# TensorE's queue in attention with fewer waits, and the convolution stage's channels on VectorE alone

### What is the reference?

```python
def tok(x, ...):                       # x: (8, 64, 64, 64)
    y = relu(bn(einsum('oc,bchw->bohw', conv1_w, x) + conv1_b))
    wdyn = einsum('ok,bkhw->bohw', conv2_w, y) + conv2_b       # 9 taps for every pixel
    out = einsum('bckhw,bkhw->bchw', unfold3x3(x), wdyn)
    return out.reshape(b, h * w, c)

def attn(x, ...):                      # 4096 tokens, 8 heads of 8
    density = (std(x) + grad(x)) * 0.5
    high_info = density > mean(density) + 0.5 * std(density)
    mask = where((abs(i - j) < 16) | high_info[j], 0, -1e10)
    return softmax(q @ k.T * scale + mask) @ v @ w_proj + b_proj

h = tok(x); h = h + attn(layernorm(h)); h = h + mixture_of_experts(layernorm(h))
```

### Which lines change?

In `conv_norm` the split at channel 46 goes: VectorE convolves, centres and scales all 64 channels, and GpSimd keeps only the sum `hb`. The clearing of `xs` is split by row offset instead of by channel. In `attend` the three semaphores of GpSimd's copies become one, `s_stage`, counted in the order of the copies (six per iteration). TensorE waits once for two scores whose banks come free together, computes the next wait's value between two waits by one addition to the last, and has no `settle` in the loop. The four matmuls of a maxima block alternate between the two halves of the rows. At the end of a unit the order is changed somewhat: both scores of the last pair come after both parts of the products with the first values.

```diff
-    CD = 46
...
-                convolve(nc.vector, st, p, 0, CD, s_conv_v)
+                convolve(nc.vector, st, p, 0, C, s_conv_v)
...
-                convolve(nc.gpsimd, st, p, CD, C, s_conv_p)
...
-            def maxima_keys(e, staged, m, slot):
-                if m % 2 == 0:
-                    pe.wait_ge(s_km, staged * 2 + (PRIME + m // 2 + 1))
-                pe.wait_ge(s_mr, e + (PRIME - 1))
-                settle(pe)
...
+            def maxima(g, m, slot, entries=1):
                 j = m // 2
                 for i in range(2):
                     sub = 2 * (m % 2) + i
+                    for hh in range(2):
+                        last = mm(ps_m[:, slot, hh, ITER * i:ITER * i + ITER],
+                                  qm[half(hh), g, j, 128 * sub:128 * sub + 128], km[half(hh), j, :],
+                                  start=True, stop=True)
+                last.then_inc(s_mx, entries)
...
-                def score(it, p, hh, banks, freed):
+                def score(p, hh, banks=None):
                     c, jj = p // 2, p % 2
-                    if jj == 0 and hh == 0:
-                        pe.wait_ge(s_ks, (k + it) * 2 + (PRIME + c + 1))
-                    pe.wait_ge(s_pr, pr + it * 8 + freed)
-                    settle(pe)
...
+                def both(p, more, windows, freed, staged, entry, following):
+                    pe.wait_ge(s_pr, freed)
+                    staged = pe.snap(staged)
+                    pe.wait_ge(s_stage, staged)
+                    entry = pe.snap(entry)
+                    for hh in range(2):
+                        score(p, hh)
+                    if more:
+                        pe.wait_ge(s_mr, entry)
+                        following = pe.snap(following)
+                        maxima(*more)
...
+                def one_by_one(p, c, more, windows, made, entry, following):
+                    pe.wait_ge(s_pr, made)
+                    freed = pe.snap(made + 1)
+                    values(c, 0)
+                    score(p, 0)
+                    pe.wait_ge(s_pr, freed)
+                    entry = pe.snap(entry)
+                    score(p, 1)
+                    if more:
+                        pe.wait_ge(s_mr, entry)
+                        following = pe.snap(following(freed))
+                        maxima(*more)
...
-                def body(it):
-                    values(it - 1, 1, 1)
-                    quarter(it, 2, block_of(it + 1, 2, it * 4 + 4))
-                    values(it, 0, 0)
...
-                    quarter(it, 3, block_of(it + 1, 3, it * 4 + 5))
-                    values(it, 0, 1)
-                    quarter(it + 1, 0, block_of(it + 2, 0, it * 4 + 6))
-                    values(it, 1, 0)
-                    quarter(it + 1, 1, block_of(it + 2, 1, it * 4 + 7))
+                def body(it, at_e, late, m3_entries, after1, windows):
...
+                    staged, entry, made = both(2, more(2, 0), None, freed, z + it * 6 + (PRIME + 5),
+                                               at_e + (PRIME - 1), freed + 1)
+                    entry, freed = one_by_one(3, 0, more(3, 1, m3_entries), None, made, entry + 1, lambda v: v + 2)
+                    if after1:
+                        after1()
+                    values(0, 1)
+                    staged, entry, made = both(0, ...)
+                    entry, freed = one_by_one(1, 1, ...)
+                    values(1, 1)
...
-                g_.tensor_copy(ks[:, c, :, :], ...).then_inc(s_ks, 1)
+                g_.tensor_copy(ks[:, c, :, :], ...).then_inc(s_stage, copies)
```

More of the change, by code:

```diff
@@ L106, in conv_norm @@
         s_dch, s_pch = sem("s_dch"), sem("s_pch")
-        s_conv_v, s_conv_p, s_hb, s_mean = sem("s_conv_v"), sem("s_conv_p"), sem("s_hb"), sem("s_mean")
-        s_cen_v, s_cen_p, s_sq, s_rstd = sem("s_cen_v"), sem("s_cen_p"), sem("s_sq"), sem("s_rstd")
-        s_xn_v, s_xn_p, s_df, s_gr = sem("s_xn_v"), sem("s_xn_p"), sem("s_df"), sem("s_gr")
+        s_conv_v, s_hb, s_mean = sem("s_conv_v"), sem("s_hb"), sem("s_mean")
+        s_cen_v, s_sq, s_rstd = sem("s_cen_v"), sem("s_sq"), sem("s_rstd")
+        s_xn_v, s_df, s_gr = sem("s_xn_v"), sem("s_df"), sem("s_gr")
         s_hst, s_xst, s_var, s_root = sem("s_hst"), sem("s_xst"), sem("s_var"), sem("s_root")
@@ L287, in _ @@
                 settle(dve)
-                nc.vector.tensor_tensor(channels(p, 0, CD), channels(p, 0, CD),
-                                        rows[:, 1, 0:CD, None].to_broadcast([128, CD, W]), ALU.subtract
+                nc.vector.tensor_tensor(channels(p, 0, C), channels(p, 0, C),
+                                        rows[:, 1, :, None].to_broadcast([128, C, W]), ALU.subtract
                                         ).then_inc(s_cen_v, 1)
@@ L300, in _ @@
                 settle(dve)
-                nc.vector.tensor_tensor(channels(p, 0, CD), channels(p, 0, CD),
-                                        rows[:, 3, 0:CD, None].to_broadcast([128, CD, W]), ALU.mult
+                nc.vector.tensor_tensor(channels(p, 0, C), channels(p, 0, C),
+                                        rows[:, 3, :, None].to_broadcast([128, C, W]), ALU.mult
                                         ).then_inc(s_xn_v, 1)
@@ L317, in _ @@
         def _(pool):
-            nc.gpsimd.memset(xs[:, :, CD:, :], 0.0)
+            nc.gpsimd.memset(xs[:, 2:3, :, :], 0.0)
             nc.gpsimd.memset(keep["one_rows"][:, :], 0.0)
@@ L355, in _ @@
                     [128, C, W]), ALU.add).then_inc(s_hb, 1)
[L356 to L368, removed]
 def select_keys(nc, d, keep):
@@ L801, in attend @@
         s_qm, s_qe, s_kl = ([sem(f"{n}{g}") for g in range(G)] for n in ["s_qm", "s_qe", "s_kl"])
-        (s_sc, s_pr, s_pv, s_mx, s_mr, s_km, s_ks, s_vs) = (sem(n) for n in [
-            "s_sc", "s_pr", "s_pv", "s_mx", "s_mr", "s_km", "s_ks", "s_vs"])
+        (s_sc, s_pr, s_pv, s_mx, s_mr, s_stage) = (sem(n) for n in [
+            "s_sc", "s_pr", "s_pv", "s_mx", "s_mr", "s_stage"])
         (s_fm, s_mts, s_mt, s_row, s_loc, s_pvl, s_ot, s_inv, s_on, s_ont, s_onc, s_fin, s_mch, s_mlm,
@@ L819, in __init__ @@
                 self.reg_e, self.reg_k = eng.alloc_register("entries"), eng.alloc_register("key_blocks")
-                eng.reg_mov(self.reg_e, 0)
-                eng.reg_mov(self.reg_k, 0)
+                self.reg_z = eng.alloc_register("staged")
+                for reg in (self.reg_e, self.reg_k, self.reg_z):
+                    eng.reg_mov(reg, 0)
             def batch(self, b):
@@ L830, in unit @@
                 self.k = self.eng.snap(self.reg_k)
+                self.z = self.eng.snap(self.reg_z)
                 self.pr = self.eng.snap(self.k * 8 + (U * 4 + PRIME))
@@ L835, in lead_done @@
                 self.eng.reg_add(self.reg_e, self.reg_e, self.n * 4 + 8)
+                self.eng.reg_add(self.reg_z, self.reg_z, self.n * 2 + 2)
             def unit_done(self, ahead, ahead2):
@@ L839, in unit_done @@
                 self.eng.reg_add(self.reg_k, self.reg_k, self.n)
+                self.eng.reg_add(self.reg_z, self.reg_z, self.n * 6)
         def schedule(eng, count, lead, unit):
@@ L1061, in lead @@
             def lead(b):
-                n, e, k = count.n, count.e, count.k
+                n, e, z = count.n, count.e, count.z
                 T = b * NQ
@@ L1067, in lead @@
                     for m in range(4):
-                        maxima_block(0, e + (it * 4 + (2 + m)), k + it, m, m % 2)
+                        if m % 2 == 0:
+                            pe.wait_ge(s_stage, z + it * 2 + (PRIME + m // 2 + 1))
+                        pe.wait_ge(s_mr, e + (it * 4 + (PRIME + 1 + m)))
+                        settle(pe)
+                        maxima(0, m, m % 2)
                 for j in range(2):
@@ L1072, in lead @@
                 for m in range(4):
-                    maxima_block(1, e + (n * 4 + (4 + m)), k + n, m, m % 2)
+                    if m % 2 == 0:
+                        pe.wait_ge(s_stage, z + n * 2 + (PRIME + m // 2 + 1))
+                    pe.wait_ge(s_mr, e + (n * 4 + (PRIME + 3 + m)))
+                    settle(pe)
+                    maxima(1, m, m % 2)
                 local_first(T, 0, T * G, count.pr)
@@ L1095, in unit @@
                 U = T * G + g
-                n, e, k, pr, pv = count.n, count.e, count.k, count.pr, count.pv
+                n, e, z, pr = count.n, count.e, count.z, count.pr
                 ex = e + (4 if ahead else 0)
@@ L1109, in local_values, with values @@
                     last.then_inc(s_pvl, 1)
-                def score(it, p, hh, banks, freed):
+                def score(p, hh, banks=None):
                     c, jj = p // 2, p % 2
-                    if jj == 0 and hh == 0:
-                        pe.wait_ge(s_ks, (k + it) * 2 + (PRIME + c + 1))
-                    pe.wait_ge(s_pr, pr + it * 8 + freed)
-                    settle(pe)
```

(181 more changed lines are left out.)

53 lines of the change are left out of this document (4 added, 49 removed).

### What does the profiler show before the change?

The page is one execution under the profiler, slowest core; times in us unless marked ns, Lnnn a source line. Parts: engine busy times, 40 slices in busy tenths (PEclk is TensorE's granted clock), DMA queues, the critical chain, the costliest instruction groups (busy, mean ns, idle before and its releaser), DMA issues. The chain is left out here.

```text
span 7836.1 us, 227725 instructions
## 1 busy us (share of the span) xinstructions
PE 6070.9 (77%) x65070; PEld 2716.2 (35%) x65071; DVE 4946.2 (63%) x5231; ACT 4285.1 (55%) x7527; POOL 2536.1 (32%) x5214
## 2 busy tenths in 40 slices
PE   1231879588888888888888888888888888864998
PEld 1111657233333333333333333333333333332554
DVE  5666334477677767775776766777677667744554
ACT  0000435266667656765666667566567756652443
POOL 5555750122222222222222222222222222201888
PEclk6565555699899989998998999899899989976999
DMA  4441877311010001001110111111100101110000
GB/s 73 85 77 22 225 195 161 71 36 23 21 32 21 20 18 32 22 20 31 23 24 22 35 23 24 31 23 24 30 22 20 23 19 23 24 42 14 27 27 29
DMA packets 673653, 336.26 MB, mean 43 GB/s; under 512 B 536840, under 2 KB 611656, under 8 KB 672456
## 3 DMA queue, kind: packets, MB, share of 16 engines
q1 hardware_dynamic: 598984, 300.70, 17.3%
q10 hardware_dynamic: 65792, 16.78, 1.0%
q0 software_dynamic: 8192, 8.40, 0.4%
HBM read 186.35 MB, written 136.85 MB: 41 GB/s over the span
## 5 line engine op out<-in xcount | busy, mean ns | idle before, releaser
L1349 DVE TENSOR_REDUCE a_mx<-a_ps_m 128x1024 f32 (+1 forms) x2752 | 3270.6, 1222 | 1281.4 <-PE a_ps_m L1013 1253.7
L1293 ACT ACTIVATE a_probs<-a_ps_s 128x512 f32<-128x512 f32 x5504 | 2982.3, 595 | 1036.7 <-PE a_ps_s L1118 1025.3
L1139 PE MATMUL a_ps_o<-a_probs,a_vs 128*9 128x256 f32 x22016 | 1752.6, 386 | 23.7 <-ACT a_probs L1293 4.1
L1118 PE MATMUL a_ps_s<-a_qe,a_ks 64*128 64x512 bf16 x5504 | 1372.0, 398 | 155.3 <-ACT a_probs L1281 84.9
L1013 PE MATMUL a_ps_m<-a_km,a_qm 64*128 64x256 bf16 x11008 | 1178.9, 290 | 179.3 <-DVE a_mx L1349 91.7
L1480 POOL COPY a_ks<-a_kc 128x256 bf16 x1376 | 550.6, 400 | 2212.4 <-PE a_ps_s L1118 1825.1
L1474 POOL COPY a_km<-a_kc 128x256 bf16 x1376 | 550.5, 400 | 1483.2 <-PE a_ps_m L1013 1227.4
L1118 PEld LDWEIGHTS a_ps_s<-a_qe,a_ks 64*128 64x128 bf16 x5504 | 398.4, 94 | 1384.9 <-issue 1316.4
L1013 PEld LDWEIGHTS a_ps_m<-a_km,a_qm 64*128 64x128 bf16 x11008 | 463.8, 96 | 770.2 <-issue 705.5
L1139 PEld LDWEIGHTS a_ps_o<-a_probs,a_vs 128*9 128x9 f32 x22016 | 365.1, 88 | 542.1 <-issue 515.5
L1281 ACT ACTIVATE a_probs<-a_ps_s 96x512 f32<-96x512 f32 x512 | 275.8, 588 | 478.2 <-PE a_ps_o L1139 294.5
(11 more groups left out here) (245 smaller groups left out, 6592.3 us busy)
## 6 DMA issues: line engine op xcount, KB each, us to landing
op_dram<-part SPq DMA_DIRECT2D x224, 256.0 KB
v_dram<-vt SPq DMA_DIRECT2D x64, 288.0 KB, 5.1
a_kl<-op_dram SPq DMA_DIRECT2D x256, 68.0 KB
op_dram<-part SPq DMA_DIRECT2D x32, 512.0 KB
a_qm<-op_dram SPq DMA_DIRECT2D x256, 64.0 KB, 2.0
a_qe<-op_dram SPq DMA_DIRECT2D x256, 64.0 KB, 1.9
xs<-in_x SPq DMA_DIRECT2D x16, 1008.0 KB
a_vl<-v_dram SPq DMA_DIRECT2D x128, 72.0 KB, 2.6
```

Of the source, the lines that this page charges most:

```text
L1118: mm(ps_s[:, banks[hh], :], ks[half(hh), c, jj, :], qe[half(hh), g, jj, :], start=True, stop=True).then_inc(s_sc, 1)
L1139: last = mm(ps_o[32 * h:32 * h + VW, n0:n0 + Q // 2], vs[:, c, VW * h:VW * h + VW], probs[:, c, h, n0:n0 + Q // 2], start=False, stop=end, ...
L1293: nc.scalar.activation(probs[:, c, 2 * jj + hh, :], ps_s[:, banks[hh], :], ACT.Exp).then_inc(s_pr, 1)
L1349: v.tensor_reduce(out, ps_m[:, slot, :, :].rearrange("p hh (i n) -> p hh i n", i=2), AX.X, ALU.max).then_inc(s_mr, entries)
```

### What were the times without the change?

| | |
|---|---|
| median of three runs (lowest to highest) | 7835.03 us (7829.08 to 7843.42) |
| the profiled execution's own time, and its span | 7838.36 us, 7836.1 us |
| granted TensorE clock, mean | 0.841 |
| busy share of the span: PE, PEld, DVE, ACT, POOL | 77%, 35%, 63%, 55%, 32% |

### Faster or slower?

New time over old: 0.974, so faster.

| | before | after |
|---|---|---|
| median of four runs (lowest to highest) | 7837.22 us (7829.08 to 7843.42) | 7632.03 us (7628.33 to 7638.8) |
| ratio, 95% interval | | 0.974 (0.9723 to 0.9757) |
| span of the profiled execution | 7836.1 us | 7629.5 us |
| granted TensorE clock, mean | 0.841 | 0.816 |

The kernel became 205 us faster, half of the forecast saving of 420, and ended just above the forecast range.

What follows compares the result with a forecast made beforehand. With TensorE's queue shortened, VectorE's reductions and the exponential-to-score loop were to bound attention. Savings of 60 (convolution), 300 (steady halves) and 60 (unit boundaries), 420 in sum, took 7835 to about 7415 us, range 7200 to 7630.

Steps and rivals of the forecast that it cites:

- The convolution: Convolution stage: a step on VectorE alone takes about 4.45 us instead of 5.38, saving 60 us with centring and scaling.
- What paces the attention loop: Attention's steady loop: TensorE's queue stops setting the pace; half an iteration goes from 2.78 to about 2.5 us, saving 0.27.
- How many halves: Attention: 2752 reductions make 1376 half iterations, 1,120 of them counted as steady, together saving 300 us.
- The boundaries: Beginnings and ends of attention's units, 128 of them: 0.5 us saved each, 60 us in all.
- The way to end slower: Attention: second wait and register additions lengthen all 1376 halves by 0.1 us, giving about 7910 us; chance of slower 0.05.

### Why the kernel became faster, and by half of what was forecast

The measured saving of 205 us has one main cause and a smaller one, and a loss that takes part of them back. The main cause is that TensorE's queue in the attention loop lost its semaphore increments: half an iteration, two pairs of scores, went from 2.703 to 2.419 us, 185 us over 644 halves. With only the 14 increments per iteration put back the half was 2.704 us again and the kernel took 7872 us instead of 7632. The smaller cause is the convolution on VectorE alone: 59 us, measured by itself. The loss, 39 us, lies at the boundaries of attention's units, each of which is one block of queries with one of two groups of heads: 9 us at their beginnings (up to the seventh pair of scores), 27 at their ends (from the first pair of the last iteration), 3 in the last units of the images.

**The convolution: right.** The forecast took 5.38 us for a step shared by both engines and 4.45 for one on VectorE alone, 60 us in all, because one engine waited for the other. The step took 4.43, and the change of this stage alone saved 59 us. The timeline before bears the reason out: the engines' shares ended in turn, 2.3 and 3.1 us after one another, so that a shared step cost about the sum of both.

**What paces the attention loop: right, its sizes in part by luck.** The forecast said that TensorE was late by its queue and not by its matmuls, and that VectorE's 2.36 to 2.41 us and the loop between exponential and score would set the pace once the queue was shorter. VectorE's ten reductions now run without a gap, and half an iteration saved 0.28 us where 0.27 was forecast. That the difference came out owes something to chance: both of its ends, 2.78 and 2.5, were 0.08 us too high, and the mean is made of first halves that became slower, 2.63 us instead of 2.46, and later ones that reached 2.33 to 2.38. The price of the queue is larger than its records show: an increment is shown with 0.051 us, but the next weight load starts 0.076 after it, and another increment 0.151. The Trainium skill's Perfetto Trace Analysis (Sequencer-only Instruction) says that of such an instruction the profile shows only the execution, neither the wait nor the push of the semaphore behind it; the spacing here agrees. In the forecast's words the change dropped waits and increments alike; in the run with the increments back and the waits still merged nothing of the loop's gain was left, so fewer waits alone gain nothing. Fewer increments with all the old waits were not tried.

**How many halves: wrong, and the largest miss.** The forecast said "The 2752 reductions make 1376 halves, of which I count 1,120 as steady: 300 us". A unit has five or six iterations, and its first one and a half and its last lie outside the loop, or wait for other things. 644 halves are steady, and at 0.28 us each they gave 185 us; 46 more in the images' last but one units gave 14. This was to be had from the rows: 2752 reductions are four per iteration, so 688 iterations, over 128 units 5.4 each.

**The boundaries: wrong in sign.** The forecast gave the beginnings and ends 0.5 us of saving per unit, 60 us; they lost 39. What it had in mind is there: with the increments put back the boundaries took 67 us more than after the change, 14 of them in the loops of the images' last but one units. What it put at nothing is the clock and the price of the new order. In the units of the first group, where the clock is low at the beginning before and after, a beginning went from 15.34 to 14.63 us. In those of the second it went from 11.83 to 12.72, although one with the clock up takes 10.52 us with the changed head and the old end, against 11.40 in the kernel before: the clock no longer stays up. Before, it fell to its lower level, 1.2 GHz, at the beginning of 20 of 56 second-group units; after, in all 56. Two edits of the change bring this about. The new order at a unit's end does the last useful matmuls early and leaves TensorE idle ahead of ScalarE's copy of the maxima, 1.10 us instead of 0.24 in the median of the second-group units; with the old order the kernel took 7573 us, and the clock fell in 42. The merged wait for a unit's first two scores adds to it: with the old waits as well the kernel took 7494 us, and the clock fell in 23 of the units.

That the clock is a cause of its own, not only a companion of the delay, is shown by a run that removed no wait and restored no order, but repeated matmuls with the same results where TensorE was idle. It put more work into every unit and was 68 us faster than the change, 7564 us; the clock fell in 15 of 56 units, and the mean beginning of a second-group unit went from 12.72 us to 10.91. The Trainium skill's TensorE: Matmul & The Clock Gate (Part 1) calls the throttled clock the default state, which activity releases; this run agrees. In the first group, where the clock fell in 50 of 56 units all the same, the added work made a beginning slower, 15.81 us instead of 14.63. The forecast priced the clock nowhere.

At the units' ends the clock has a part too. After the change it was low for 1.2 us in the mean end of a first-group unit; in the kernel before, with the old order and with the repeated matmuls it was low in no end. The ends came to 1337 us after the change, 1316 with the repeated matmuls and 1298 with the old order. So of the 39 us that the new order costs there, 21 go with the clock, and some 18 stay with the order, the repeated matmuls' own time included.

**The way to end slower: not seen.** The second wait behind the freed bank was said to lengthen the loop from exponential to score; the loop became shorter by 0.28 us.

Open: what else decides whether the clock falls. With the convolution alone changed, and attention as before, it fell in 29 second-group units instead of 20; with the old order at the end it fell in all 35 units of five iterations, but in only 7 of the 21 of six. No run here tells why. The first-group units begin with a fallen clock in every run, before and after (in 50 of 56 with the repeated matmuls), and nothing here was made to change that.

### What carries over to other kernels?

Count an engine's queue by instructions, not by the time their records show: putting back fourteen increments per iteration that nobody waited for undid the whole gain of the loop. Before a saving per turn is multiplied, count the turns that really lie in the steady loop; with five or six iterations per unit the boundaries are more than half of attention's time. A tidier order that does work earlier can leave a hole behind it, and here TensorE's clock fell a few us after such a hole of 1.1 us, so compare the granted clock stretch by stretch, and not only its mean.

### What did the runs show that was not expected?

Repeating matmuls that change nothing made the kernel faster: about 1.7 us of added TensorE work per unit (an estimate from the timeline, where each of the eight repeated pieces takes some 0.21 us), and 68 us less time.

The alternation of a maxima block's matmuls between the halves of the rows made no difference that can be told: 7641 us without it, 7632 with it, with overlapping intervals of the ratios.
